# Two-layer graph kernel: the first layer's products in column order, row sums kept for all rows at once

### What is the reference?

```python
def _lap_mul(A, x):
    d = 1.0 / jnp.sqrt(jnp.sum(A, axis=-1))
    return d[:, None] * (A @ (d[:, None] * x))
z = _lap_mul(A, x) @ W1 + b1
z = jax.nn.leaky_relu(z, negative_slope=0.1)
sq = jnp.sum(z * z, axis=-1)
d2 = jnp.maximum(sq[:, None] + sq[None, :] - 2.0 * (z @ z.T), 0.0)
S = jnp.exp(-jnp.sqrt(d2 + 1e-10) / 2.0)
S = jnp.where(ranks < 4, S, 0.0)          # ranks: of each row of S, largest first
out = _lap_mul(S + A, x) @ W2 + b2
return _layernorm(x + out)
```

### What was edited?

The loads follow a fixed table: each entry names row, column, whether its row sum is taken (`t`), how it is multiplied (`n` native, `p` parts, `-` not), and which of 13 quarter buffers (before: 12) its four quarters go to. Tiles, native products and products of parts are as many as before (96, 38, 26). Products are made column by column, every one in PSUM banks of its own (three pairs in turn), and VectorE adds each of the first 56 to `U`. Row sums of up to eight rows run at once, each quarter added in two steps of 1024 columns by VectorE; TensorE folds them over the partitions in one go. Where VectorE does its other work is set by tables of quarter numbers (`SUMS`, `SCALED`, `LOWS`, `ADDED`). Before the first product only `x @ W1` is computed; `x @ W2` is computed just ahead of the second layer, from a second load of `x`. The factors `d` of column 7's blocks come by a broadcast DMA instead of a diagonal on GpSimd and a product; the split of the squares moves from GpSimd to ScalarE and TensorE.

```diff
-HI1, LO1 = (4, 5, 6), (7, 8)
...
+TILES = """
+    01t-0123 02t-4567 03t-89ab 04t-c012 05t-3456 06t-789a 07t-bc01 00tn2345
+    12t-6789 13t-abc0 10tn1678 14t-92a3 20tnbc40 15t-5167 30tn982a 16t-3bc4
+    40tn0516 17t-7982 50tna3bc 11tn4051 60tn6798 70tn2a3b 23t-c679 21tn8420
+    24t-a35b 31tn1c67 25t-9842 41tn0a35 26t-b1c6 01-n7984 27t-7290 51tna834
+    22tn5b1c 61tn6729 71tn0a83 34t-4672 32tn950a 35t-b813 42tnc467 36t-2950
+    02-nab81 52tn3ac4 37t-b687 62tn1295 33tn03ac 12-n4b68 72tn7124 45t-9b56
+    43tn8712 46t-409b 03-n35a6 53tnc871 13-n4203 47t-9b5a 63tn6514 44t-c203
+    23-n8925 73tn0134 56t-7ba2 54tn50c1 04-p3245 64tn0321 57t-4503 14-p4251
+    24-p0342 34-p5103 55t-4251 74tn0342 44-p5103 67t-4251 65tn0342 05-p5103
+    15-p4251 25-p0342 75tn5103 35-p4251 66t-4023 45-p5140 55-p2351 76tn4023
+    06-p5140 16-p2513 26-p4025 36-p1340 46-p2513 77t-4025 56-p1340 66-p2513
+    07-p4253 17-p4253 27-p4253 37-p4253 47-p4253 57-p4253 67-p4253 77-p4253
+""".split()
+LOADS = [(int(t[0]), int(t[1]), t[2], t[3]) for t in TILES]
+PLACES = [int(place, 16) for t in TILES for place in t[4:]]
...
+TOTALS = {0: 0, 1: 30, 2: 63, 3: 94, 4: 120, 5: 155, 6: 184, 7: 216}
+SUMS, SCALED = {0: 34, 1: 82, 2: 135, 3: 187, 4: 229, 5: 271, 6: 310, 7: 346}, \
+    {0: 35, 1: 83, 2: 136, 3: 188, 4: 230, 5: 272, 6: 311, 7: 347}
+LOWS, HIGHS = {4: 231, 5: 273, 6: 313, 7: 349}, {4: 240, 5: 284, 6: 314, 7: 350}
+ADDED = [
+    41, 46, 51, 57, 64, 72, 79, 84, 89, 94, 99, 105, 112, 123, 130, 137, 142, 146, 151, 157, 166, 172, 179,
+    189, 194, 198, 207, 216, 221, 228, 233, 238, 243, 247, 252, 258, 262, 266, 273, 278, 283, 290, 294, 298,
+    303, 307, 314, 318, 323, 326, 330, 334, 338, 342, 350, 354,
+]
+RAW_TAIL, HI1, LO1 = (2, 3, 4, 5), (6, 7, 8, 9), (10, 11, 12)
...
+        sums = nc.alloc_sbuf_tensor_at("sums", [P, 4, SB], F32, offset=sqp_at)
+        sums = [rsum[:, :]] + [sums[:, t, :] for t in range(4)] + [part[:, t, :] for t in range(2)] + [rsum[:, :]]
...
+            def load_d(f):
+                if f < 3:
+                    if f < 2:
+                        column_done(sp, 4 + f)
+                    sp.wait_ge(d_stored, 16)
+                else:
+                    sp.wait_ge(z_step, (f - 3) * Z_OPS + 2)
+                    sp.wait_ge(d_stored, 32)
+                sp.dma_start(d_all[f % 3], d_dram[f:f + 1, :].partition_broadcast(P)).then_inc(d_in[f % 3], 16)
...
+                    store_d(0, 6)
+                    for t in range(3):
+                        load_d(t)
+                if f == 3:
+                    store_d(6, NS)
+                if f > 3:
+                    load_d(f - 1)
...
+            sp.wait_ge(z_step, (NS - 1) * Z_OPS + 2)
+            sp.dma_start(x_again, xt).then_inc(x_back, 16)
...
+            def pair_for(g):
+                if g < TAIL:
+                    if g >= 3:
+                        pe.wait_ge(added, g - 2)
+                    return 2 * (g % 3)
...
+            def totals(g, k):
+                for i, q in TOTALS.items():
+                    if q == 4 * g + k:
+                        n = max(n for n in range(len(LOADS)) if LOADS[n][0] == i and LOADS[n][2] == "t")
+                        pe.wait_ge(summed, summed_after(n, 3))
+                        if i:
+                            pe.wait_ge(rn_ready, i)
+                        for b in range(BS):
+                            mm = pe.matmul(ps[:, SMALL, b:b + 1], sums[i][:, b * P:(b + 1) * P], ones[:, 0:1],
+                                           start=True, stop=True)
+                        mm.then_inc(rnat_done, 1)
...
+            def product(g, n):
                 col = LOADS[n][1]
...
+                pair = pair_for(g)
                 for k in range(4):
-                    slot = raw_slot[4 * n + k]
-                    pe.wait_ge(raw_in[slot], 16 * raw_turn[4 * n + k])
+                    totals(g, k)
+                    if k == 0:
+                        pe.wait_ge(y_ready, col + 1)
+                    landed(pe, n, k)
                     for c in range(2):
                         for b in range(2):
                             mm = pe.matmul(ps[:, pair + c, :], Y[:, col * BS + 2 * k + b, :],
-                                           quarter[:, slot, b, c * CH:(c + 1) * CH],
-                                           start=(first and k + b == 0), stop=(last and k == 3 and b == 1),
+                                           quarter[:, PLACES[4 * n + k], b, c * CH:(c + 1) * CH],
+                                           start=(k + b == 0), stop=(k == 3 and b == 1),
                                            skip_group_check=True)
                     mm.then_inc(w_used, 1)
...
+            def squares(f):
+                pe.wait_ge(zsq_ready, f + 1)
                 if f:
-                    pe.wait_ge(sq_kept, f)
+                    pe.wait_ge(part_kept, 3 * f)
                 else:
-                    pe.wait_ge(row_kept, NS - 1)
+                    pe.wait_ge(added, max(t for t in range(TAIL) if t % 3 == 0) + 1)
                 for c in range(2):
-                    mm = pe.matmul(ps[:, c, :], ones[:, :],
-                                   diag[:, c * HB:(c + 1) * HB, :].rearrange("p b i -> p (b i)"),
-                                   start=True, stop=True)
-                mm.then_inc(bc_done, 1)
...
+            def take_off(f, t):
+                pe.wait_ge(part_kept, 3 * f + t + 1)
+                for c in range(2):
+                    mm = pe.matmul(ps[:, c, :], mean[:, t, :], sqp[:, f * SB + c * CH:f * SB + (c + 1) * CH],
+                                   start=False, stop=(t == 1), skip_group_check=True)
...
+            for j in range(NS):
+                pe.wait_ge(xt_in[j // HB], 16)
+                if j >= 3:
+                    pe.wait_ge(proj_kept, j - 2)
+                for b in range(BS):
+                    mm = pe.matmul(ps[:, 2 * (j % 3) + b // HB, (b % HB) * P:(b % HB + 1) * P],
+                                   xt_all[:, (j * BS + b) * P:(j * BS + b + 1) * P], w12s[:, 0:D],
+                                   start=True, stop=True)
...
                 mm.then_inc(turned, 1)
             pe.wait_ge(folded, 4 + NS * NB)
+            pe.wait_ge(x_back, 16)
+            for j in range(NS):
+                pair = (2, 0, 4, 6, 0, 4, 6, 0)[j]
+                if j > 3:
+                    pe.wait_ge(q_ready, j - 2)
+                for b in range(BS):
+                    mm = pe.matmul(ps[:, pair + b // HB, (b % HB) * P:(b % HB + 1) * P],
+                                   x_again[:, (j * BS + b) * P:(j * BS + b + 1) * P], w12s[:, D:2 * D],
+                                   start=True, stop=True)
+                mm.then_inc(q_proj_done, 1)
             for i in range(NS):
                 for j in range(NS):
                     product_of_tile(i, j)
...
+            def keep_part(f, t):
+                if t:
+                    act.wait_ge(part_off, 2 * f + t)
+                else:
+                    act.wait_ge(sq_done, f + 1)
+                    act.wait_ge(rnat_done, NS)
+                p0 = (0, 64, 96)[t]
+                act.activation(sqp[p0:P, f * SB:(f + 1) * SB], ps[p0:P, 0:2, :].rearrange("p c i -> p (c i)"),
+                               ACT.Copy).then_inc(part_kept, 1)
...
+            def sum_quarter(n, k):
+                row = LOADS[n][0]
+                place = PLACES[4 * n + k]
+                landed(dve, n, k)
+                if k == 0 and not any(t[0] == row and t[2] == "t" for t in LOADS[:n]):
+                    if row == NS - 1:
+                        dve.wait_ge(rnat_done, 1)
+                    dve.tensor_tensor(sums[row], quarter[:, place, 0, :], quarter[:, place, 1, :], ALU.add
+                                      ).then_inc(summed, 1)
+                    return
+                for b in range(2):
+                    dve.wait_ge(summed, summed_after(n, k) - 2 + b)
+                    dve.tensor_tensor(sums[row], sums[row], quarter[:, place, b, :], ALU.add).then_inc(summed, 1)
...
+            def scale_weights(i):
+                cols = slice(i * BS, (i + 1) * BS)
+                dve.wait_ge(d_ready, i + 1)
+                dve.wait_ge(proj_kept, NS)
+                dve.tensor_tensor(Y[:, cols, :], Y[:, cols, :], over(dn[:, cols], D), ALU.mult).then_inc(y_ready, 1)
...
+            def add_product(g):
+                row, col = LOADS[PRODUCTS[g]][:2]
+                u = U[:, row * SB:(row + 1) * SB]
+                multiplied(dve, PRODUCTS[g])
+                if g:
+                    dve.wait_ge(added, g)
+                if col == 0:
+                    dve.tensor_copy(u, banks(g)).then_inc(added, 1)
+                else:
+                    dve.tensor_tensor(u, u, banks(g), ALU.add).then_inc(added, 1)
+            def due(q):
+                for g, before in enumerate(ADDED):
+                    if before == q:
+                        add_product(g)
```

(187 more changed lines are left out.)

339 lines of the change are left out of this document (104 added, 235 removed).

### What does the profiler show before the change?

The page is one execution under the profiler, slowest core; times in us unless marked ns, Lnnn a source line. Parts: engine busy times, 40 slices in busy tenths (PEclk is TensorE's granted clock), DMA queues, the critical chain, the costliest instruction groups (busy, mean ns, idle before and its releaser), DMA issues.

```text
span 3022.3 us, 32798 instructions
## 1 busy us (share of the span) xinstructions
PE 2653.9 (88%) x10138; PEld 1762.5 (58%) x10218; DVE 2557.3 (85%) x2041; ACT 1349.5 (45%) x2533; POOL 1231.5 (41%) x801
## 2 busy tenths in 40 slices
PE   4526779999999898799999999999938999999997
PEld 3312334455555465466666666666627878778776
DVE  5686566687867788599999999999978999999998
ACT  3000000123233255344444444444446888888786
POOL 0000000000000127544444444444438888888886
PEclk8758889999999998899999999999969999999999
DMA  9798889998988866411111111111148999999996
GB/s 405 306 402 349 332 374 375 381 393 321 363 335 331 334 246 217 152 39 39 39 40 39 39 39 41 41 41 40 39 132 329 385 404 405 401 401 405 397 400 259
DMA packets 160168, 756.31 MB, mean 250 GB/s; under 512 B 20433, under 2 KB 61522, under 8 KB 77906
## 3 DMA queue, kind: packets, MB, share of 16 engines
q1 hardware_dynamic: 128978, 696.43, 58.5%
q0 software_dynamic: 20480, 50.36, 5.3%
q10 hardware_dynamic: 10624, 8.39, 0.8%
HBM read 738.33 MB, written 16.78 MB: 250 GB/s over the span
## 4 chain that ended last, share of the span: by engine, by line
PE 60%; DMA 14%; DVE 13%; issue 9%; ACT 2%; POOL 2%; SPq 0%; DVEq 0%; POOLq 0%; ACTq 0%
PE ps L574 24%; PE ps L442 13%; DMA ring<-at 12%; PE ps L485 9%; PE ps L576 7%; PE ps L462 5%; DVE quarter_part L1048 4%; DVE quarter_part L859 3%; PE ps L501 1%; DVE sums L838 1%; ACT quarter_part L755 1%; DVE U L1121 1%; POOL diag L1263 1%; POOL U L1263 1%; DMA diag<-q_dram,part 0%
## 5 line engine op out<-in xcount | busy, mean ns | idle before, releaser
L574 PE MATMUL ps<-z_hi,zst 128*128 128x512 f32 x2048 | 877.0, 487 | 9.7 <-DVEq L955 9.7
L485 PE MATMUL ps<-quarter_part,q_hi 128*128 128x512 f32 x2048 | 638.5, 393 | 78.7 <-DVE q_lo L1103 52.1
L838 DVE TENSOR_TENSOR sums<-sums,ring 128x2048 f32<-128x2048 f32 x224 | 506.2, 2289 | 159.5 <-DMA ring<-at 159.0
L1048 DVE TENSOR_TENSOR quarter_part<-ring,quarter_part 128x2048 fp32r<-128x2048 f32 x256 | 591.9, 2354 | 42.1 <-ACT quarter_part L755 28.5
L442 PE MATMUL ps<-ring,Y 128*128 128x512 f32 x1216 | 548.9, 612 | 49.7 <-DMA ring<-at 38.4
L755 ACT ACTIVATE quarter_part<-ring 128x2048 fp32r<-128x2048 f32 x256 | 489.2, 1919 | 138.5 <-DMA ring<-at 100.4
L729 ACT ACTIVATE ystage<-ps 128x512 f32<-128x512 f32 x512 | 305.2, 596 | 512.4 <-PE ps L576 455.0
L485 PEld LDWEIGHTS ps<-quarter_part,q_hi 128*128 128x128 f32 x2048 | 385.3, 189 | 166.7 <-issue 74.3
L442 PEld LDWEIGHTS ps<-ring,Y 128*128 128x128 f32 x1216 | 237.9, 197 | 347.7 <-issue 333.7
L574 PEld LDWEIGHTS ps<-z_hi,zst 128*128 128x128 f32 x2048 | 398.2, 194 | 55.8 <-DVEq L955 10.0
L1205 POOL TENSOR_TENSOR dn<-rn,mhalf 128x8 f32<-128x8 f32 x8 | 14.7, 1839 | 1010.0 <-ACT rn L602 1010.0
(11 more groups left out here) (122 smaller groups left out, 2749.1 us busy)
## 6 DMA issues: line engine op xcount, KB each, us to landing
ring<-at SPq DMA_DIRECT2D x640, 1024.0 KB, 8.9
U<-xt SPq DMA_DIRECT2D x2, 2048.0 KB, 9.6
xw_dram<-diag ACTq DMA_DIRECT2D x16, 256.0 KB, 7.1
z_dram<-part ACTq DMA_DIRECT2D x8, 512.0 KB, 4.8
Y<-xw_dram SPq DMA_DIRECT2D x1, 4096.0 KB, 15.1
ztmp<-z_dram SPq DMA_DIRECT2D x64, 64.0 KB, 1.8
q_dram<-Y SPq DMA_DIRECT2D x8, 512.0 KB, 5.9
U<-x SPq DMA_DIRECT2D x8, 512.0 KB, 10.5
```

The lines of the kernel that those rows point to most:

```text
L485: mm = pe.matmul(ps[:, pair + c, :], w[:, j * BS + 2 * k + b, :], quarter_part[:, a, b, c * CH:(c + 1) * CH], start=(j + k + b == 0 and a ...
L574: pe.matmul(ps[:, pair + c, :], zst[:, q % 2, w, :], v[:, cols], start=(t == 0), stop=False)
L838: dve.tensor_tensor(sums[:, k % 2], sums[:, k % 2], quarter[:, slot, :, :], ALU.add).then_inc(summed, 1)
L1048: dve.tensor_tensor(quarter_part[:, LO2[v % len(LO2)], :, :], quarter[:, RAW2[v % len(RAW2)], :, :], quarter_part[:, HI2[v % len(HI2)], :, ...
```

### How fast was the old version?

| | |
|---|---|
| Median of 3 runs | 3019.44 us (3016.61 to 3029.72) |
| Profiled execution, own time | 3024.08 us |
| Its span in the profile | 3022.3 us, mean granted clock 0.938 |
| PE busy | 2653.9 us (88%) |
| DVE busy | 2557.3 us (85%) |
| ACT busy | 1349.5 us (45%) |
| POOL busy | 1231.5 us (41%) |
| HBM read | 738.33 MB, 250 GB/s over the span |
| Rate in most slices of the second layer | 401 to 405 GB/s |

### Did it help?

The kernel now needs 3.4% less time.

| | before | after |
|---|---|---|
| Median time | 3024.58 us | 2915.51 us (2913.89 to 2935.79) |
| Ratio to before, 95% interval | | 0.9655 (0.9602 to 0.9707) |
| Span of the profiled execution | 3022.3 us | 2913.0 us |
| Scores begin | 1260.7 us | 1155.3 us |
| First to last score matmul | 949.0 us | 949.9 us |

The change is 109 us faster, and 105 us of that are in the first layer. `x @ W2` ahead of the second layer costs 4.4 us, and from the second layer's first product on 9.2 us are saved.

What follows compares the result with a forecast made beforehand. Loads (about 1000 us) and VectorE (some 1005 us) were to bound the first layer; with a 12 us start and 95 us of waits, scores begin at about 1115 us. 3019 - 145 + 8 gives about 2882 us, between 2840 and 2955.

Steps and rivals of the forecast that it cites:

- the scores begin 105 us earlier instead of 145: End of the first layer: the scores were to start at about 1115 us instead of 1260.7 us, 145 us earlier.
- The stage order makes loads wait for buffers that products or VectorE hold.: First layer before the change: said to hold transfers to 332, 328 and near the end 231 GB/s.
- VectorE as second bound, with some 1005 us of work.: First layer: VectorE's work was to grow from about 910 to some 1005 us, beside loads of about 1000 us.
- The sums, forecast 45 us dearer: VectorE in the first layer: sums in 504 steps of 1024 columns were to cost some 45 us more.
- The 95 us for gaps and waits.: First layer: gaps between dependent sums, waits in a fixed order and the last block's tail, together some 95 us.
- 8 us for x @ W2 ahead of the second layer.: Directly ahead of the second layer: computing x @ W2 there was to cost about 8 us.
- The way to a slower kernel: First layer: clock near 0.65, TensorE holds the buffers, time ends near 3125 us; chance of slower 0.04.
- The 27 us: Columns 0 to 3: each of 32 native products was to cost about 27 us if the clock stays near 0.65.

### Why was the prediction right, and where its reason was not?

**The main cause.** The time fell from 3024.6 to 2915.5 us, and 105 of these 109 us are in the first layer, which ends where the scores begin. More than half of them come from where a load is put. In the kernel before each load goes to the next of 12 quarter buffers strictly in turn. Tiles that are only summed leave their buffer once VectorE has added them; tiles that are multiplied keep it until TensorE has come to them. In turn, the queue stands at a buffer that a product holds while younger ones are free: its waits for native products came to 550 us, up to 40.4 us at a time. The kernel before, in its own order and with its own 12 buffers, but with a table that sends each load to the buffer that comes free first, took 2955.5 us, 68 us less (ratio 0.9768, 0.9720 to 0.9815), 60 of them in the first layer. Take the table out of the changed kernel and let the loads ahead of the first product of parts go round in turn, and it takes 2972.8 us, 57 us more. The work from 100 to 600 us shows the same for the loads: the kernel before, the same with the table, the changed kernel in turn, and the changed kernel (PE is the first column after the length, GB/s the last).

```profile
100.00:600.00 500.00, 357.90 (x903) 176.79 (x904) 327.23 (x150) 25.82 (x54) 12.16 (x6) 0.83 0.88 357
100.00:600.00 500.00, 405.35 (x1063) 207.38 (x1064) 381.73 (x175) 44.05 (x64) 11.29 (x6) 0.87 0.99 404
100.00:600.00 500.00, 416.73 (x912) 183.37 (x913) 407.42 (x340) 0.00 (x0) 10.42 (x4) 0.89 0.88 357
100.00:600.00 500.00, 440.98 (x1013) 196.50 (x1014) 446.16 (x373) 0.00 (x0) 10.42 (x4) 0.94 0.97 400
```

In turn it is 357 GB/s in either order, with the table 400 to 404. The start of the scores adds up in the same way:

| | in turn | table of places |
|---|---|---|
| order of before | 1260.7 us | 1200.6 us |
| column order and the rest of the change | 1213.2 us | 1155.3 us |

The table is worth 60 us in one order and 58 us in the other, the rest of the change 47 us or 45 us.

**What the rest is.** Column order gives TensorE products earlier: 81.5 us of work between 100 and 200 us, against 36.5 us before and 46.4 us before with a table. But it also lines up the products of parts one after another, and these want buffers for their parts. With three buffers for first parts and two for the rest, as before, instead of four and three, the changed kernel takes 3005.6 us, its table of places in use: 90 us more than with them, and 50 us slower than the old order with a table and those buffers. So the column order gains only together with this room; with neither table nor room it took 3079.8 us, more than the kernel before. In the old order a third buffer for the rest, taken from the quarters, left the time as it was (2955.8 us); four and three were not tried there. The last 45 us belong to the column order together with its buffers for parts. How they divide between that and the smaller parts of the change (products added by VectorE, no work of GpSimd in the last column) was not separated.

**The forecast of a faster kernel with time 2882 us, 2840 to 2955 us.** The time lies inside. The gain was 109 us where 137 us were forecast. Some of that nearness is luck: the scores begin 105 us earlier instead of 145, and 9 us come from the second layer, of which the forecast said that it keeps its length.

**"The stage order makes loads wait for buffers that products or VectorE hold."** The waits were there and were the reason for the low rates (357 GB/s from 100 to 600 us). The step that failed is to put them down to the stage order: with the order kept and only the places changed, that stretch ran at 404 GB/s, and with the column order but places in turn it stayed at 357. Halving the native products of the kernel before took 93 us off it (2933.4 us) and brought that stretch to 392 GB/s; halving VectorE's additions left it at 355, with the scores 15 us earlier (3000.7 us). So TensorE held the buffers.

**VectorE as second bound, with some 1005 us of work.** It was busy for 968.5 us until the scores began, and the DMA queue's waits for it grew from 430 to 680 us. That it is now the bound is not shown: from 100 to 600 us TensorE was as busy (441 us, VectorE 446 us), and no run took work from VectorE in the changed kernel. The sums, forecast 45 us dearer, came to 56 us more: 607 us in steps of 1224 ns and 10 us in first additions, against 506 us, 36 us in first additions and 18 us for a final sum that is gone. The subtractions became cheaper, 2286 ns instead of 2489 each, together 22 us.

**The 95 us for gaps and waits.** This is the term that was too small, and the reason why the gain fell short. VectorE's 968.5 us, begun at 12 us, would have ended at 981 us; the scores began at 1155.3 us, so waits and the tail were 175 us, 80 us more than forecast. That VectorE's work was put 36 us too high hid nearly half of it. Part of the 175 us was a cost that the forecast did not hold at all: the factors d go to memory as single values, which took 22.6 us on the chain of waits; the queue waits for them to land (22.2 us) before it loads them again, and the loads of the last column stand behind that. Stored in runs of 8 values instead, which leaves the factors in another order, the kernel took 2888.2 us, 27 us less. Near the end the store of the last block of z but one took 22.5 us on the chain, against 8.3 us for the last store in the kernel before. It went out just behind the loads of x and of the second layer's first four quarters, and ScalarE waited 13.4 us for it:

```profile
1125.58 0.33 SPq L392 DMA_DIRECT2D Y<-xt  x1
1125.95 2.15 SPq L401 DMA_DIRECT2D quarter<-at  x4
1126.71 0.38 ACTq L716 DMA_DIRECT2D z_dram<-part  x1
1149.26 1.02 ACT L713 ACTIVATE part<-ps 128x1024 f32<-128x1024 f32 x1 [13.42 <-DMA z_dram<-part]
```

That these loads slowed it is likely but was not tried. Some 40 of the 80 us stay open.

**8 us for x @ W2 ahead of the second layer.** It was 4.4 us (57.1 us against 52.7 us between the last score and the first product): its first four blocks are multiplied while VectorE still finishes the neighbours.

**The way to a slower kernel**, a low clock while the native products of the first columns run, at 27 us each: the granted clock was 0.88 from 100 to 200 us and 0.93 to 1.00 from 200 to 600 us, and a native matmul took 613 ns against 612 ns before. It didn't happen. The 27 us also did not follow from the row that it was read from: 13.73 us divided by 0.65 is 21 us, and in that stretch of the kernel before 40 native matmuls took 19.3 us, so 15.4 us for a product of 32.

### What carries over to other kernels?

Where loads with different lifetimes share a ring of buffers, look at what the DMA queue itself waits for before moving any work: if it waits long for the slow consumer while buffers of the fast consumer are free, give each load the buffer that comes free first, which here was worth 60 us without touching the order. Compare rates over a long stretch: in the first 100 us of it the new order alone seemed to do the same (408 GB/s in turn), and then fell back. A new order of the work can need room elsewhere (here buffers for parts, 90 us), so test the order with the old room and the old order with the new table before crediting either. And a transfer of 24 KB is not small if it is made of single values (22.6 us to land, against 4.9 us in runs of 8).

### What did the runs show of the hardware?

The store of 6144 single factors, 24 KB, took 22.6 us to land, and the one of 2048 took 14.4 us; ScalarE sat 25.6 us without a quarter behind the first. The transfers of that stretch, 955 to 1030 us, and then the two stores in runs of 8 values:

```profile
DMA packets 10455, 14.75 MB, mean 197 GB/s; under 512 B 8468, under 2 KB 8468, under 8 KB 8852
...
d_dram<-dn SPq DMA_DIRECT2D x1, 24.0 KB, 22.6
d_dram<-dn SPq DMA_DIRECT2D x1, 8.0 KB, 14.4
```

```profile
d_dram<-dn SPq DMA_DIRECT2D x1, 24.0 KB, 4.9
d_dram<-dn SPq DMA_DIRECT2D x1, 8.0 KB, 4.5
```

The Trainium skill, in "DMA: Bandwidth & Descriptors" under "Rules for kernel authors", says that a last dimension that is not contiguous becomes one descriptor per element; the trace agrees, with 8468 small packets where the two stores have 8192 values.

VectorE's instructions of the last column became faster without being changed. The same scaled maximum on 128 x 1024 values, before (GpSimd splits the squares in that stretch) and after (it does not):

```profile
L923 DVE SCALAR_TENSOR_TENSOR U<-U 128x1024 f32<-128x1024 f32 x8 | 15.9, 1987 | 0.3
```

```profile
L938 DVE SCALAR_TENSOR_TENSOR U<-U 128x1024 f32<-128x1024 f32 x8 | 9.8, 1225 | 0.3
```

The subtraction that makes second parts went from 2831 to 2289 ns in that column, which over 32 of them is 17 us. The Trainium skill, in "SBUF — State Buffer" under "SBUF: two separate sides", says that VectorE and GpSimd share a pair of ports that one instruction holds for its whole length, VectorE's when it reads two inputs from SBUF beside a GpSimd instruction that reads SBUF. Both VectorE instructions above read two inputs from SBUF, so the trace fits that; no run here took GpSimd's work away alone, so the cause is not shown.
